# Both input products of every fourth scan state on GpSimd, in a selective-scan network on one Trainium2 core

## The chip, the cores and the metric

One core of a Trainium2 chip runs the whole program. The metric is the device time of one execution in microseconds. VectorE, GpSimd (POOL in the profile), ScalarE (ACT), TensorE (PE) and the DMA queue of SyncE (SP) work side by side and meet at semaphores.

## What is computed

The input is (2, 1024, 128). Four residual stages follow each other, each behind a layer normalisation: a Mamba block, a feed-forward stage with a sine, an attention with the softmax over the queries, and the feed-forward stage again. The change lies in the Mamba block's selective scan over E = 256 channels and 16 states:

```
def _selective_scan(u, delta, A, Bm, Cm, Dp):
    def step(h, inp):
        d_t, B_t, C_t, u_t = inp
        dA = jnp.exp(d_t[..., None] * A)
        h = dA * h + (d_t * u_t)[..., None] * B_t[:, None, :]
        y = jnp.einsum('ben,bn->be', h, C_t)
        return (h, y)
...
x = x + mamba(layernorm(x))
x = x + ffn(layernorm(x))
x = x + attention(layernorm(x))
x = x + ffn(layernorm(x))
```

All arithmetic is float32.

## The kernel before

Channels lie on the 128 partitions in two halves (h = 0, 1), time along the free axis. The scan goes over four chunks of 512 time steps (q = 0 to 3; two chunks make a batch) and in each chunk over 16 states, in four groups of four (i = 0 to 3; r = 0 to 3 is the state in its group). Each state and half is one step of the chain:

- TensorE spreads the state's row of B over the partitions into one PSUM bank (`b_row`, L1297). There is one such bank, so the next row waits until VectorE has used the last (`dbu_ready`).
- ScalarE makes the decay dA = exp(delta A) in PSUM (`decays`, L679), one bank for each half.
- VectorE multiplies the B row by delta u into `dbu` (`drive`, L958), and runs the recurrence as one scan instruction (`scan`, L975) into `hs`. `drive` of a state stands before `scan` of the state ahead of it.
- GpSimd multiplies hs by the C row (`products`, L498) into `prod`; the C rows come from DRAM, spread by DMA (L422).
- TensorE adds `prod` into the sum y with an identity matrix (`y_sum`, L1303), one state behind the scan.

`dbu`, `hs` and `prod` have four slots (`SLOTS`): two states of two halves. A step may write a slot when the step four before it has been used.

One product is an exception already before the change. For r = 3 and h = 1 GpSimd makes `dbu` itself, from B rows that a DMA of 1 MB per chunk spreads into `b_rows` (L418). It does so at the end of `products` of the second state (r = 1), two states ahead, in the last slot (L503):

```
if r == 1:
    b, c = q // NCH, q % NCH
    pool.wait_ge(b_loaded, 16 * (q + 1))
    pool.wait_ge(du_ready, q + 1)
    g.tensor_tensor(dbu[:, SLOTS - 1, :], b_rows[:, i, :], du[:, b, 1, c * CH:(c + 1) * CH], ALU.mult)\
        .then_inc(pool_dbu_ready, 1)
```

SP loads `b_rows` of a chunk just before the last pair of the chunk's C rows (for the first chunk before the second pair), when the former chunk's `pool_dbu_ready` count is full; each of SP's loads of C rows waits for the products that used the place before, and for its own landing.

Every engine works through its own program in order. During chunks 0 and 1 a table (`BESIDE`) puts the preparation of the later chunks behind each state on every engine: the convolution (L1262, copied out by ScalarE at L591), the z projection (L1268, copied at L591, then a SiLU at L618 to L622), the small projection xdb (L1276), dt (L1284, softplus at L589), the splitting of B in three bf16 parts (L928, L932), transposes, norms (GpSimd L449 to L461). On TensorE the order behind a state is: B row of the state after next, `y_sum` of the state before, then the table's matmuls. A feed-forward stage (L1356, L703 to L712, L1011 to L1025, L1364) follows for batch 0, and during chunks 2 and 3 the attention of batch 0 is woven in: scores (L1395), the row maximum on VectorE (L1054), transposes (L1406) and the product with V (L1417). Batch 1 then goes through its own stages without a scan beside them.

Of the kernel before, what the change touches and what calls it, by code (L numbers as in the profile page):

```python
# [23 lines left out]
EH = E // P  # L24
# [124 lines left out]
def build(nc, hidden, norm_w, w_in, conv_w, w_x, w_dt, b_dt, a_log, d_param, w_out,  # L149
          w_q, w_k, w_v, w1, b1, phases, q_real, q_imag, w2, b2, out):  # L150
    with ExitStack() as ctx:
# [188 lines left out]
        def is0(v):  # L340
            return isinstance(v, int) and v == 0
# [17 lines left out]
        def b3_full(k):  # L359

            return xdb[0:B3, cols(k)]

        def xT_of(b):
            return xnT[:, b, KCONV - 1:]
# [17 lines left out]
        def _(sp):  # L382
# [23 lines left out]
            for q in range(BATCH * NCH):  # L406
# [6 lines left out]
                for g in range(NST // 2):  # L413
                    if g == (NST // 2 - 1 if q else 1):
                        if q:
                            sp.wait_ge(pool_dbu_ready, NST // NPT * q)
                        src = bc_dram[b, NPT - 1:NST:NPT, c * CH:(c + 1) * CH].partition_broadcast(P)
                        sp.dma_start(b_rows[:, :, :], src).then_inc(b_loaded, 16)  # L418
# [13 lines left out]
        def _(pool):  # L432
# [50 lines left out]
            ins.then_inc(consts_made, 1)  # L483

            def products(q, i, r):

                k = i * (2 * NPT) + (q * STEPS + 2 * r)
                c_row = flat(c_all[:, bass.ds(i * NPT + r, 1), :])
                for h in range(EH):
                    if h == 0 and r % 2 == 0:  # L490
                        pool.wait_ge(c_loaded, i * 32 + (16 * (q * NST // 2 + r // 2 + 1)))
                    pool.wait_ge(h_ready, k + (h + 1))
                    if not (q == 0 and is0(i) and r < 2):
                        pool.wait_ge(y_added, k + (h + 1 - SLOTS))
                    if not isinstance(i, int):
                        pool.nop(nofuse=True)
                    sl = (2 * r + h) % SLOTS
                    g.tensor_tensor(prod[:, sl, :], hs[:, sl, :], c_row, ALU.mult).then_inc(prod_ready, 1)  # L498
                if r == 1:
                    b, c = q // NCH, q % NCH  # L500
                    pool.wait_ge(b_loaded, 16 * (q + 1))
                    pool.wait_ge(du_ready, q + 1)
                    g.tensor_tensor(dbu[:, SLOTS - 1, :], b_rows[:, i, :], du[:, b, 1, c * CH:(c + 1) * CH], ALU.mult)\  # L503
                        .then_inc(pool_dbu_ready, 1)

# [332 lines left out]
        def _(dve):  # L838
# [109 lines left out]
            def drive(q, i, r):  # L948

                b, c = q // NCH, q % NCH  # L950
                for h in range(EH):
                    if h == 0:
                        dve.wait_ge(B_ready, i * NPT + (q * NST + r + 1))
                    if not (q == 0 and is0(i) and r < 2):
                        dve.wait_ge(h_ready, i * (2 * NPT) + (q * STEPS + 2 * r + h + 1 - SLOTS))
                    if (r, h) == (NPT - 1, 1):
                        continue
                    v_.tensor_tensor(dbu[:, (2 * r + h) % SLOTS, :], ps[:, BB, :], du[:, b, h, c * CH:(c + 1) * CH], ALU.mult)\  # L958
                        .then_inc(dbu_ready, EH if r == NPT - 1 else 1)

            def scan(q, i, r):
# [3 lines left out]
                for h in range(EH):  # L965
                    sl = (2 * r + h) % SLOTS
                    if (r, h) == (NPT - 1, 1):
                        dve.wait_ge(pool_dbu_ready, NST // NPT * q + i + 1)
                    else:
                        dve.wait_ge(dbu_ready, k + (h + 1))  # L970
                    dve.wait_ge(dA_ready, k + (h + 1))
# [250 lines left out]
        def _(pe):  # L1222
# [69 lines left out]
            def b_row(q, i, r):  # L1292

                b, c = q // NCH, q % NCH
                if not (q == 0 and is0(i) and r == 0):
                    pe.wait_ge(dbu_ready, i * (2 * NPT) + (q * STEPS + 2 * r))
                mm(ps[:, BB, :], flat(bsel[:, bass.ds(i * NPT + r, 1), :]), b3[:, b, c * CH:(c + 1) * CH],  # L1297
# [252 lines left out]
```

## Time and profile before

| | |
|---|---|
| time, median of 3 runs (lowest to highest) | 480.39 us (479.71 to 480.62) |
| the profiled execution: time, span | 480.41 us, 478.6 us |
| mean granted TensorE clock | 0.923 of 2.4 GHz |
| busy share of the span: PE, DVE, ACT, POOL | 80%, 77%, 55%, 55% |
| chunks 0 and 1 (from the first scan to the last) | 31.1 to 170.4 us |
| feed-forward stage of batch 0 and the start of the attention | 170.4 to 222.1 us |
| chunks 2 and 3 | 222.1 to 348.6 us |

The busy shares are averages over these stages, which do not have the same limit; the chain of waits of the page spreads over VectorE, TensorE, ScalarE and GpSimd accordingly. In the rows below, a number in brackets behind a row is the engine's idle time before it, and the arrow names what ended it.

### The profile page before, as it was taken

The numbers are of one execution on the slowest core, as the hardware profiler recorded it, in microseconds if no ns is written. First come the engines' busy times: TensorE is split into PE (matmuls) and PEld (weight loads), VectorE is DVE, ScalarE is ACT, GpSimd is POOL, SyncE is SP. The second block draws the span as 40 slices with busy tenths as digits, with TensorE's granted clock in tenths as the row PEclk, the third lists the DMA queues.
The fourth block names the chain that finished last, engine by engine and source line by source line (L and its number), as shares of the span: only waits on it lengthen the run. The fifth ranks groups of instructions, "written<-read, shape, count | busy, mean of one in ns | idle before, by whom it ended". The sixth has DMA issues, their size and how long they took to land. (4 is left out here: it accounts for less than half of the span.)

```text
span 478.6 us, 4884 instructions
## 1 busy us (share of the span) xinstructions
PE 381.1 (80%) x1392; PEld 217.0 (45%) x1392; DVE 370.0 (77%) x626; ACT 261.1 (55%) x460; POOL 261.9 (55%) x273
## 2 busy tenths in 40 slices
PE   1969966969997674846998878987779788799784
PEld 1324422524442223633455435643357666387663
DVE  5899779976598946455999999999928984255466
ACT  2366797743758454625665545444527783433573
POOL 5828847855388793041888767777744605000340
PEclk9979978998998689789999989999979995999989
DMA  6244423340014250000122160000000000000001
GB/s 184 62 118 152 135 91 133 132 131 1 0 49 147 74 176 8 0 0 0 49 84 88 45 170 7 2 0 0 0 1 1 23 0 22 1 2 1 0 1 44
DMA packets 18026, 25.53 MB, mean 53 GB/s; under 512 B 2192, under 2 KB 7120, under 8 KB 18000
## 3 DMA queue, kind: packets, MB, share of 16 engines
q1 hardware_dynamic: 18000, 25.23, 17.3%
q8 instruction: 11, 0.18, 0.2%
q14 instruction: 15, 0.12, 0.1%
HBM read 23.92 MB, written 1.31 MB: 53 GB/s over the span
## 5 line engine op out<-in xcount | busy, mean ns | idle before, releaser
L498 POOL TENSOR_TENSOR prod<-hs,c_all 128x512 f32<-128x512 f32 x128 | 163.3, 1297 | 75.5 <-DVE hs L975 48.0
L1303 PE MATMUL ps<-prod,ident 128*128 128x512 f32 x256 | 133.1, 643 | 8.7 <-DVE y L994 4.6
L679 ACT ACTIVATE ps<-delta,a_sb 128x512 f32<-128x512 f32 x128 | 87.9, 691 | 68.1 <-DVE hs L975 67.3
L958 DVE TENSOR_TENSOR dbu<-ps,du 128x512 f32<-128x512 f32 x112 | 72.0, 677 | 15.9 <-PE ps L1297 15.7
L975 DVE TENSOR_TENSOR_SCAN hs<-ps,state,dbu 128x512 f32<-128x512 f32 x64 | 78.2, 1264 | 6.1 <-issue 6.1
L975 DVE TENSOR_TENSOR_SCAN hs<-ps,dbu 128x512 f32<-128x512 f32 x64 | 74.5, 1204 | 7.6 <-issue 5.4
L1303 PEld LDWEIGHTS ps<-prod,ident 128*128 128x128 f32 x256 | 50.8, 202 | 58.9 <-issue 38.4
L449 POOL TENSOR_TENSOR rstd<-var_eps,minus_half 128x4 f32<-128x4 f32 (+1 forms) x15 | 16.3, 1089 | 101.0 <-DVE var_eps L847 96.6
L1297 PE MATMUL ps<-b,bsel 96*128 96x512 bf16 x64 | 25.7, 402 | 37.1 <-DVE dbu L958 36.0
L1364 PEld LDWEIGHTS ps<-w_sb,u 128*128 128x128 f32 x256 | 35.7, 208 | 19.2 <-DVE u L1025 13.2
L1356 PE MATMUL ps<-xnT,w_sb 128*128 128x512 f32 x64 | 38.9, 704 | 7.0 <-DVE y L994 2.4
L1364 PE MATMUL ps<-w_sb,u 128*128 128x128 f32 x256 | 38.2, 297 | 7.2 <-DVE u L1025 7.2
L1417 PEld LDWEIGHTS ps<-ebuf,delta 128*128 128x128 f32 x256 | 32.5, 200 | 13.2 <-issue 13.2
L1019 DVE SCALAR_TENSOR_TENSOR u<-delta,coef,ps 128x512 f32<-128x512 f32 x32 | 23.8, 745 | 18.5 <-ACT delta L712 18.0
L1417 PE MATMUL ps<-ebuf,delta 128*128 128x128 f32 x256 | 33.1, 285 | 5.8 <-DVE rinv L1062 3.8
L1297 PEld LDWEIGHTS ps<-b,bsel 96*128 96x128 bf16 x64 | 6.2, 97 | 64.6 <-DVE dbu L958 59.1
L1262 PE MATMUL ps<-xnT,wconv 128*128 128x512 f32 x64 | 32.6, 643 | 0.7 <-ACT xnT L591 0.7
L1011 DVE SCALAR_TENSOR_TENSOR s2buf<-s2buf,sbuf_ 128x512 f32<-128x512 f32 x32 | 24.4, 762 | 10.8 <-ACT s2buf L708 10.8
L1054 DVE TENSOR_REDUCE mx<-ps 128x1 f32<-128x1024 f32 x16 | 19.4, 1210 | 15.5 <-PE ps L1395 15.5
L703 ACT ACTIVATE sbuf_<-ps,b_turns 128x512 f32<-128x512 f32 x32 | 21.7, 677 | 15.6 <-PE ps L1356 15.4
L731 ACT ACTIVATE zs<-ps,negm 128x1024 f32<-128x1024 f32 x16 | 17.8, 1115 | 21.9 <-DVE negm L1056 21.9
L461 POOL TENSOR_SCALAR xn<-x_tok,rstd,shift 128x128 f32<-128x128 f32 x48 | 24.1, 515 | 7.1 <-PE ps L1238 6.0
(126 smaller groups left out, 526.2 us busy)
## 6 DMA issues: line engine op xcount, KB each, us to landing
c_all<-bc_scratch SPq DMA_DIRECT2D x32, 512.0 KB, 3.7
b_rows<-bc_scratch SPq DMA_DIRECT2D x4, 1024.0 KB, 8.6
out_dram<-x_tok SPq DMA_DIRECT2D x4, 256.0 KB, 2.3
x_tok<-ttn_a_hidden_states_dram SPq DMA_DIRECT2D x2, 256.0 KB, 2.8
hs<-in_L_attn_a_conv_w_dram SPq DMA_DIRECT2D x1, 512.0 KB, 4.4
x_tok<-ttn_a_hidden_states_dram SPq DMA_DIRECT2D x1, 512.0 KB, 4.0
w_sb<-in_L_ffn_W_dram SPq DMA_DIRECT2D x2, 256.0 KB, 3.7
win_sb<-in_L_attn_a_W_in_dram SPq DMA_DIRECT2D x1, 256.0 KB, 3.5
```

The costliest lines, as they stand in the source:

```text
L461: ins = g.tensor_scalar(xn[:, t, :], x_of(b)[:, t, :], rstd[:, t:t + 1], shift[:, t:t + 1], ALU.mult, ALU.add)
L498: g.tensor_tensor(prod[:, sl, :], hs[:, sl, :], c_row, ALU.mult).then_inc(prod_ready, 1)
L679: s.activation(ps[:, DA + h, :], delta[:, b, h, c * CH:(c + 1) * CH], ACT.Exp, scale=a_sb[:, h, bass.ds(i * NPT + r, 1)]).then_inc(dA_read ...
L958: v_.tensor_tensor(dbu[:, (2 * r + h) % SLOTS, :], ps[:, BB, :], du[:, b, h, c * CH:(c + 1) * CH], ALU.mult)\
L975: v_.tensor_tensor_scan(hs[:, sl, :], ps[:, DA + h, :], dbu[:, sl, :], initial, ALU.mult, ALU.add)\
L1011: v_.scalar_tensor_tensor(part[:, sl, :], whole[:, sl, :], ROUND, turn[:, sl, :], ALU.subtract, ALU.subtract)\
L1262: ins = mm(ps[:, bank, :], wconv_v[:, tap, h, :], xnT[:, b, tap + c * CH:tap + (c + 1) * CH], start=(tap == 0), stop=(tap == KCONV - 1))
L1297: mm(ps[:, BB, :], flat(bsel[:, bass.ds(i * NPT + r, 1), :]), b3[:, b, c * CH:(c + 1) * CH], start=True, stop=True).then_inc(B_ready, 1)
L1303: mm(ps[:, YY + h, :], ident[:, :], prod[:, (2 * r + h) % SLOTS, :], start=is0(i) and r == 0, stop=True, skip_group_check=True).then_inc(y ...
L1356: mm(ps[:, UP[(U - units[0]) % 3], :], w1_v[:, U % FC, :], xT_of(b)[:, cols(h)], start=True, stop=True).then_inc(hid_in_psum, 1)
L1364: ins = mm(ps[:, SUM[g_ % 2], i * D:(i + 1) * D], act_sb[:, U % SLOTS, i * P:(i + 1) * P], w2_sb[:, f, :], start=(f == 0 and i == 0), stop ...
L1417: ins = mm(ps[:, bank, 0:D], pT[:, par, i, :], vt[:, i, :], start=(i == 0), stop=(i == TILES - 1))
```

## The change

For r = 3 GpSimd makes both halves of `dbu`, in slots 2 and 3. Each of the two stands in front of one of the two products of the second state (`fourth_state`, called in `products` behind the wait for the scan whose slot it reuses); the wait for `b_loaded` is now in front of the first of them. VectorE has no `drive` for r = 3, TensorE no `b_row`; the counts of `B_ready`, `dbu_ready` and `pool_dbu_ready` are changed to match, with `b_rows_of` counting three B rows per group.

```diff
+        def b_rows_of(q, i, r):
+            return (NPT - 1) * (NST // NPT * q + i) + r
...
                         if q:
-                            sp.wait_ge(pool_dbu_ready, NST // NPT * q)
+                            sp.wait_ge(pool_dbu_ready, EH * NST // NPT * q)
...
+            def fourth_state(q, i, h):
+                b, c = q // NCH, q % NCH
+                if h == 0:
+                    pool.wait_ge(b_loaded, 16 * (q + 1))
+                    pool.wait_ge(du_ready, q + 1)
+                g.tensor_tensor(dbu[:, SLOTS - EH + h, :], b_rows[:, i, :], du[:, b, h, c * CH:(c + 1) * CH], ALU.mult)\
+                    .then_inc(pool_dbu_ready, 1)
...
                     pool.wait_ge(h_ready, k + (h + 1))
+                    if r == 1:
+                        fourth_state(q, i, h)
                     if not (q == 0 and is0(i) and r < 2):
                         pool.wait_ge(y_added, k + (h + 1 - SLOTS))
...
-                if r == 1:
-                    b, c = q // NCH, q % NCH
-                    pool.wait_ge(b_loaded, 16 * (q + 1))
-                    pool.wait_ge(du_ready, q + 1)
-                    g.tensor_tensor(dbu[:, SLOTS - 1, :], b_rows[:, i, :], du[:, b, 1, c * CH:(c + 1) * CH], ALU.mult)\
-                        .then_inc(pool_dbu_ready, 1)
...
             def drive(q, i, r):
                 b, c = q // NCH, q % NCH
+                if r == NPT - 1:
+                    return
                 for h in range(EH):
                     if h == 0:
-                        dve.wait_ge(B_ready, i * NPT + (q * NST + r + 1))
+                        dve.wait_ge(B_ready, b_rows_of(q, i, r) + 1)
...
-                    if (r, h) == (NPT - 1, 1):
-                        continue
...
-                        .then_inc(dbu_ready, EH if r == NPT - 1 else 1)
+                        .then_inc(dbu_ready, 1)
...
-                    if (r, h) == (NPT - 1, 1):
-                        dve.wait_ge(pool_dbu_ready, NST // NPT * q + i + 1)
+                    if r == NPT - 1:
+                        dve.wait_ge(pool_dbu_ready, EH * (NST // NPT * q + i) + h + 1)
                     else:
-                        dve.wait_ge(dbu_ready, k + (h + 1))
+                        dve.wait_ge(dbu_ready, EH * b_rows_of(q, i, r) + h + 1)
...
             def b_row(q, i, r):
                 b, c = q // NCH, q % NCH
+                if r == NPT - 1:
+                    return
                 if not (q == 0 and is0(i) and r == 0):
-                    pe.wait_ge(dbu_ready, i * (2 * NPT) + (q * STEPS + 2 * r))
+                    pe.wait_ge(dbu_ready, EH * b_rows_of(q, i, r))
```

The order on GpSimd in the first group of the first chunk, before (products of h and C at L498, the one dbu product at L503, a root of the norms at L449):

```order
L498 TENSOR_TENSOR prod<-hs,c_all 128x512 x4
L503 TENSOR_TENSOR dbu<-b_rows,du 128x512
L498 TENSOR_TENSOR prod<-hs,c_all 128x512 x2
L449 TENSOR_TENSOR rstd<-var_eps,minus_half 128x8
L498 TENSOR_TENSOR prod<-hs,c_all 128x512 x4
```

and after the change (products at L513, dbu at L495, the root at L453):

```order
L513 TENSOR_TENSOR prod<-hs,c_all 128x512 x2
L495 TENSOR_TENSOR dbu<-b_rows,du 128x512
L513 TENSOR_TENSOR prod<-hs,c_all 128x512
L495 TENSOR_TENSOR dbu<-b_rows,du 128x512
L513 TENSOR_TENSOR prod<-hs,c_all 128x512 x3
L453 TENSOR_TENSOR rstd<-var_eps,minus_half 128x8
L513 TENSOR_TENSOR prod<-hs,c_all 128x512 x4
```

The two products of the second state, which stood behind those of the first, now each have a dbu product ahead of them.

TensorE in the same group, from the z projection on, before (z at L1268, B rows at L1297, sums of products at L1303, the convolution of the next chunk at L1262, the D term at L1309):

```order
L1268 MATMUL ps<-xnT,win_sb 128x512 x2
L1297 MATMUL ps<-b,bsel 128x512
L1303 MATMUL ps<-prod,ident 128x512 x2
L1262 MATMUL ps<-xnT,wconv 128x512 x2
L1297 MATMUL ps<-b,bsel 128x512
L1309 MATMUL ps<-u,diag_d 128x512
L1303 MATMUL ps<-prod,ident 128x512 x2
L1262 MATMUL ps<-xnT,wconv 128x512 x2
```

and after (z at L1277, sums at L1314, the convolution at L1271, B rows at L1308, the D term at L1320):

```order
L1277 MATMUL ps<-xnT,win_sb 128x512 x2
L1314 MATMUL ps<-prod,ident 128x512 x2
L1271 MATMUL ps<-xnT,wconv 128x512 x2
L1308 MATMUL ps<-b,bsel 128x512
L1320 MATMUL ps<-u,diag_d 128x512
L1314 MATMUL ps<-prod,ident 128x512 x2
L1271 MATMUL ps<-xnT,wconv 128x512 x2
```

The fourth state's B row ahead of the first sum is gone; the second sum, over the second state's products, keeps its place ahead of the next convolution matmuls.

## Rows read from the trace of the kernel before

**Rows 1.** Page, groups of instructions: line, engine, names, count | busy us, mean ns | idle before.
```profile
L498 POOL TENSOR_TENSOR prod<-hs,c_all 128x512 f32<-128x512 f32 x128 | 163.3, 1297 | 75.5 <-DVE hs L975 48.0
...
L958 DVE TENSOR_TENSOR dbu<-ps,du 128x512 f32<-128x512 f32 x112 | 72.0, 677 | 15.9 <-PE ps L1297 15.7
```
**Rows 2.** Busy us by engine in one group of chunk 2: PE, PEld, DVE, ACT, POOL, clock.
```profile
252.47:267.25 14.78, 12.64 (x48) 6.82 (x48) 14.74 (x20) 8.60 (x20) 11.44 (x11) 1.00 0.21 71
```
**Rows 3.** VectorE's timeline in that group: start us, us, instruction.
```profile
259.48 0.69 DVE L958 TENSOR_TENSOR dbu<-ps,du 128x512 f32<-128x512 f32 x1
260.09 2.33 DVE L975 TENSOR_TENSOR_SCAN hs<-ps,dbu 128x512 f32<-128x512 f32 x2
```
**Rows 4.** VectorE's timeline, seam of chunks 2 and 3, and chunk 3's second group.
```profile
281.41 1.29 DVE L958 TENSOR_TENSOR dbu<-ps,du 128x512 f32<-128x512 f32 x2 [0.48 <-PE ps L1297]
...
302.11 1.29 DVE L958 TENSOR_TENSOR dbu<-ps,du 128x512 f32<-128x512 f32 x2 [0.59 <-PE ps L1297]
```
**Rows 5.** GpSimd's timeline in the group of rows 2.
```profile
257.18 2.49 POOL L498 TENSOR_TENSOR prod<-hs,c_all 128x512 f32<-128x512 f32 x2 [0.87 <-DVE hs L975]
...
265.06 2.49 POOL L498 TENSOR_TENSOR prod<-hs,c_all 128x512 f32<-128x512 f32 x2 [1.12 <-DVE hs L975]
```
**Rows 6.** Page, DMA issues: count, KB each, us from issue to landing.
```profile
b_rows<-bc_scratch SPq DMA_DIRECT2D x4, 1024.0 KB, 8.6
```
**Rows 7.** GpSimd's timeline, first group of chunk 0.
```profile
35.80 2.50 POOL L498 TENSOR_TENSOR prod<-hs,c_all 128x512 f32<-128x512 f32 x2 [0.85 <-DVE hs L975]
38.75 1.27 POOL L503 TENSOR_TENSOR dbu<-b_rows,du 128x512 f32<-128x512 f32 x1 [0.46 <-DMA b_rows<-bc_scratch]
```
**Rows 8.** TensorE's timeline, chunk 0, first and second group.
```profile
40.61 1.88 PE L1303 MATMUL ps<-prod,ident 128*128 128x512 f32 x4
...
52.21 0.38 PE L1297 MATMUL ps<-b,bsel 96*128 96x512 bf16 x1
```
**Rows 9.** ScalarE's timeline, second group of chunk 0.
```profile
56.06 0.58 ACT L591 COPY zs<-ps 128x512 f32<-128x512 f32 x1 [0.27 <-PE ps L1268]
...
62.13 0.69 ACT L679 ACTIVATE ps<-delta,a_sb 128x512 f32<-128x512 f32 x1
```
**Rows 10.** GpSimd's timeline, last group of chunk 0.
```profile
89.26 2.49 POOL L498 TENSOR_TENSOR prod<-hs,c_all 128x512 f32<-128x512 f32 x2 [0.87 <-DVE hs L975]
```
**Rows 11.** TensorE's timeline, last group of chunk 0.
```profile
92.16 1.88 PE L1303 MATMUL ps<-prod,ident 128*128 128x512 f32 x4
```
**Rows 12.** VectorE's timeline, first state of chunk 1.
```profile
99.67 1.29 DVE L958 TENSOR_TENSOR dbu<-ps,du 128x512 f32<-128x512 f32 x2 [2.31 <-PE ps L1297]
```
**Rows 13.** GpSimd's timeline, third group of chunk 1.
```profile
144.33 2.94 POOL L498 TENSOR_TENSOR prod<-hs,c_all 128x512 f32<-128x512 f32 x2 [1.46 <-DVE hs L975]
```
**Rows 14.** TensorE's timeline, third group and end of chunk 1.
```profile
147.02 1.88 PE L1303 MATMUL ps<-prod,ident 128*128 128x512 f32 x4
...
172.94 1.81 PE L1303 MATMUL ps<-prod,ident 128*128 128x512 f32 x2 [0.56 <-POOL prod L498]
```
**Rows 15.** ScalarE's timeline, third group of chunk 1.
```profile
149.80 0.69 ACT L589 ACTIVATE delta<-ps,bdt_sb 128x512 f32<-128x512 f32 x1 [0.50 <-PE ps L1284]
```
**Rows 16.** Busy us by engine at the end of chunk 1, as in rows 2.
```profile
163.95:178.87 14.92, 11.91 (x24) 4.76 (x22) 8.67 (x8) 9.72 (x12) 14.91 (x10) 0.80 0.47 138
```
**Rows 17.** VectorE's timeline, two additions to x_tok.
```profile
184.86 0.68 DVE L1001 TENSOR_TENSOR x_tok<-y,x_tok 128x512 f32<-128x512 f32 x1
...
342.03 2.39 DVE L1001 TENSOR_TENSOR x_tok<-y,x_tok 128x512 f32<-128x512 f32 x1
```
**Rows 18.** TensorE's timeline, B rows behind idle time, chunks 1 and 3.
```profile
152.21 0.39 PE L1297 MATMUL ps<-b,bsel 96*128 96x512 bf16 x1 [2.45 <-DVE dbu L958]
...
330.45 0.39 PE L1297 MATMUL ps<-b,bsel 96*128 96x512 bf16 x1 [1.50 <-DVE dbu L958]
```
**Rows 19.** Busy us by engine and clock, as in rows 2, two other stretches.
```profile
152.77:156.19 3.42, 2.96 (x4) 0.67 (x2) 2.33 (x2) 2.90 (x5) 2.64 (x5) 0.50 0.39 141
286.00:347.00 61.00, 51.93 (x206) 28.53 (x204) 59.97 (x88) 29.95 (x46) 45.08 (x44) 1.00 0.02 5
```

## The prediction

> **What bounds the kernel now.** I read the page's groups of instructions first, then the busy time of one group of four states, then the order of each engine around the moved work. The groups give the prices: a dbu product on VectorE is 677 ns, a product of h and C on GpSimd 1297 ns, and there are 112 and 128 of them [rows 1]. In a steady group of the third chunk VectorE is busy 14.74 of 14.78 us, GpSimd 11.44 and TensorE 12.64, at a granted clock of 1.00 [rows 2]. So VectorE alone sets the pace there. In this group the product that the change takes from VectorE starts at 259.48, and the scan behind it at 260.09 [rows 3]: it costs 0.61 us of the pace.
>
> The first and second chunk are different: the next layer's work is woven in beside the scan, and long stretches there end with a wait for TensorE or ScalarE. That is where the change has to be judged, because TensorE takes its work in program order, and what stands behind a sum of products waits with it.
>
> **What is removed.** VectorE loses 16 products (one in each of 16 groups; it had already left the other half to GpSimd), TensorE 16 rows of B. If all 16 counted, 16 x 0.61 = 9.8 us would go. They count only where VectorE sets the pace, in the third and fourth chunk, 8 groups: 4.9 us at most. Two of these are cut. At the seam of the two chunks and in the fourth chunk's first group VectorE itself waits for a B row from TensorE, 0.48 and 0.59 us [rows 4], so most of what it saves just before is waited there. I write off one and a half of the eight: 6.5 x 0.61 = 4.0 us gained, between 3.5 and 4.9.
>
> **What is added to GpSimd.** It gets 16 more products of 1.27 us, so a group of 11.44 busy us becomes 12.7, still under 14.78 - 0.61 = 14.17 [rows 2]. The order matters more. Today the second state's two products run back to back from 257.18, and GpSimd is idle 1.12 us before the fourth state's [rows 5]. Afterwards four instructions stand in that place: dbu, product, dbu, product. They end 4 x 1.24 = 4.96 us after the start in place of 2.49: the second product comes 2.5 us later, the next state's products 1.2. In a steady group the idle 1.12 us and the scan's own spacing take that up, and VectorE needs those slots of h only two states later. So there it costs nothing; without the idle time it would cost up to 1.2 us a group.
>
> The wait for the 1 MB of B rows also moves in front of the products. It is 8.6 us from issue to landing [rows 6], and SP issues it for the next chunk behind products that now end up to 2.5 us later. At the start of a later chunk this may hold GpSimd between 0 and 2.5 us. I take 0, since the group concerned is one whose gain is already written off.
>
> **What the later products cost in the first two chunks.** TensorE's sum over the second state's products is followed in its queue by the woven-in matmuls. There are four places where this reaches the scan.
>
> First group: GpSimd did the second state's products at 35.80 and only then waited for the B rows, until 38.75 [rows 7]. Now it waits before them. The four instructions run from 38.75, so the second product ends at 38.75 + 4.96 = 43.7. TensorE began that sum at 40.61, its second half 0.86 us later at 41.47 [rows 8]. It will begin at 43.75: 2.3 us later. TensorE shows no idle time from there up to the z projection, where ScalarE waits for it at 56.06, goes on through two tables and two SiLUs and makes the next decay at 62.13 [rows 9]. One B row less on that way, 0.38 us long at 52.21 and overlapped by its neighbour, returns some 0.2 us [rows 8]. **+2.1**, between 1.5 (if ScalarE finds part of its work to do in the wait) and 2.3.
>
> Last group of the first chunk: the four instructions run from 89.26 [rows 10] and end at 94.2. The second half of the sum was due at 92.16 + 0.86 = 93.02 [rows 11]. TensorE is late by 1.2 us, and VectorE waits 2.31 us for the B row at the end of this very queue [rows 12]. **+1.2**, between 0.6 and 1.3.
>
> Third group of the second chunk: the four run from 144.33, where one product is already stretched (2.94 us for two), and end at 149.3 to 149.8 [rows 13]. The half sum was due at 147.02 + 0.86 = 147.88 [rows 14]; the dt matmul behind it is late by 1.5 to 1.9, and ScalarE's last softplus waits for exactly that matmul [rows 15], with the decay of the next scan behind it. **+1.7**.
>
> End of the second chunk: GpSimd is busy 14.91 of 14.92 us from 163.95 on [rows 16], and TensorE waits for its product at 172.94 [rows 14] before the feed-forward stage can start. One more instruction there is **+1.25**, between 1.2 and 1.3. VectorE's 0.61 us in these eight groups ends in the same waits, so I give it nothing.
>
> **The sum.** 2.1 + 1.2 + 1.7 + 1.25 = 6.25 us lost, 4.0 gained: +2.25 us on the profiled execution's 480.41, which is 0.02 from the median of the runs. **Forecast 482.7 us**, slower. At the bounds (lost 4.8 to 6.8, gained 3.5 to 4.9) it is 480.3 to 483.7.
>
> **A rule weighed against this.** VectorE's x_tok addition L1001, both of whose inputs lie in SBUF, takes 0.68 us at 184.86 and 2.39 us at 342.03, where GpSimd is multiplying [rows 17]. Some nine such instructions stand inside the scan loops (L928, L932, L936, L1001). If half of them met one of the new GpSimd products and waited some 0.6 us more, that is 9 / 2 x 0.6 = 2.7 us: a rival. The Trainium skill ("SBUF — State Buffer", Who interferes with whom) says that a VectorE instruction with two SBUF inputs and a GpSimd instruction that reads SBUF lock each other out for a whole instruction. These two rows agree; by that rule the sum would be 485.4.
>
> **The rivals.**
> 1. *TensorE's clock falls in the first group.* TensorE would idle there twice, close together: from 40.61 to the first product's end at 41.2, and 1.7 us more up to the second's. For it: after an idle 2.45 us at 152.21 the granted clock was 0.50 (1.2 of 2.4 GHz) for 3.42 us [rows 18, 19]. Against: after 1.50 us at 330.45 it stayed at 1.00 [rows 18, 19]. The longest single gap is nearer to 1.50, so the forecast has none. A fall as long as that one costs half of 3.42 us: 484.4. Chance 0.13.
> 2. *The locked port*, as above: 485.4. For it the 2.39; against it, most of these instructions already meet a GpSimd product today. Chance 0.07.
> 3. *Faster: TensorE's lag is hidden.* If the matmuls behind the late sums had some 1.5 us to spare, the first three losses (5.0 us) vanish, the 1.25 stays because no idle time is left there, and the 4.0 decides: 480.4 - 2.75 = 477.7. It decides from the point where losses fall under 4.0 us in all. For it: most of the third and fourth chunk surely gets faster. Against: TensorE is named as what ended the wait in each of these places [rows 9, 12, 15]. Chance 0.15.
> 4. *It cancels*, losses between 3 and 5 us: 480.4. That includes that the moved products are late for their own scans; they stand two states ahead of them, so I see no sign of it. Chance 0.09.
>
> **How the numbers follow.** The forecast itself has 0.56. Times within 0.2% (0.96 us, about what a measurement of this kernel can tell from no change) are the fourth rival: 0.09. Faster 0.15, slower 0.56 + 0.13 + 0.07 = 0.76. The range goes from 479.8, which leaves out only the faster case, to 485.6, which takes in both slower rivals: about 0.17 is left out.
>
> **What would show it.** Right: steady groups of the third chunk of 14.17 us in place of 14.78; the decay that started at 62.13 later by about 2 us; a TensorE gap released by GpSimd in front of the second half of the second state's sum in the first group, the fourth, and the seventh; the sum that started at 172.94 later by some 6 us, and the end of the kernel later by less than that. Wrong: that decay still at 62.1, or TensorE without such gaps; or groups of the third chunk that stay at 14.78, with VectorE waiting for GpSimd.

## The result and the profile after

| | before | after |
|---|---|---|
| time, median (lowest to highest), same chip | 480.05 us (478.29 to 480.62) | 484.86 us (483.64 to 487.42) |
| ratio, 95% interval | | 1.0114 (1.0085 to 1.0142) |
| the profiled execution: time, span | 480.41, 478.6 us | 483.64, 481.8 us |
| mean granted TensorE clock | 0.923 | 0.928 |

The change is slower: 4.8 us by the medians, 3.2 us by the profiled executions. (Here and below the ratios leave disturbed executions out, so they can differ from the quotient of the medians.) The page's groups show the moved work, and where the idle time went (line numbers are now some ten higher):

```profile
L513 POOL TENSOR_TENSOR prod<-hs,c_all 128x512 f32<-128x512 f32 x128 | 163.5, 1300 | 40.1 <-DVE hs L984 19.8
L1314 PE MATMUL ps<-prod,ident 128*128 128x512 f32 x256 | 138.3, 657 | 27.1 <-POOL prod L513 20.3
...
L967 DVE TENSOR_TENSOR dbu<-ps,du 128x512 f32<-128x512 f32 x96 | 61.2, 678 | 19.8 <-PE ps L1308 19.6
...
L495 POOL TENSOR_TENSOR dbu<-b_rows,du 128x512 f32<-128x512 f32 x32 | 41.1, 1283 | 24.1 <-DVE hs L984 24.1
```

VectorE has 96 products in place of 112 at an unchanged price [rows 1]; TensorE's sums of products now stand idle for 20.3 us behind GpSimd's products.

In the third chunk the gain came as forecast. The same group as in [rows 2], busy time by engine:

```profile
258.31:272.49 14.18, 12.34 (x47) 6.69 (x47) 14.15 (x19) 8.54 (x20) 12.62 (x12) 1.00 0.21 75
```

It takes 14.18 us against 14.78. In the first two chunks the loss stands where it was looked for. First group, GpSimd's, TensorE's and ScalarE's timelines (start us, us, instruction, idle time before it):

```profile
39.09 1.27 POOL L495 TENSOR_TENSOR dbu<-b_rows,du 128x512 f32<-128x512 f32 x1 [4.00 <-DVE hs L984]
40.32 1.26 POOL L513 TENSOR_TENSOR prod<-hs,c_all 128x512 f32<-128x512 f32 x1
41.55 1.26 POOL L495 TENSOR_TENSOR dbu<-b_rows,du 128x512 f32<-128x512 f32 x1
...
41.64 1.12 PE L1314 MATMUL ps<-prod,ident 128*128 128x512 f32 x2 [1.11 <-POOL prod L513]
44.09 1.12 PE L1314 MATMUL ps<-prod,ident 128*128 128x512 f32 x2 [1.32 <-POOL prod L513]
...
64.64 0.69 ACT L688 ACTIVATE ps<-delta,a_sb 128x512 f32<-128x512 f32 x1
```

GpSimd starts at 39.09 in place of the second state's products at 35.80 [rows 7]; the sum begun at 40.61 [rows 8] comes in two halves at 41.64 and 44.09, and the decay of 62.13 [rows 9] at 64.64, 2.5 us late. GpSimd's first row names the scan as what ended its wait; in e2 below, where a dbu product stands in the same place, the row names the landing of the B rows. The last group of the first chunk and the third group of the second (TensorE, VectorE, ScalarE):

```profile
97.00 1.12 PE L1314 MATMUL ps<-prod,ident 128*128 128x512 f32 x2 [1.30 <-POOL prod L513]
...
103.75 1.29 DVE L967 TENSOR_TENSOR dbu<-ps,du 128x512 f32<-128x512 f32 x2 [2.31 <-PE ps L1308]
...
154.18 1.13 PE L1314 MATMUL ps<-prod,ident 128*128 128x512 f32 x2 [1.32 <-POOL prod L513]
...
156.21 0.69 ACT L598 ACTIVATE delta<-ps,bdt_sb 128x512 f32<-128x512 f32 x1 [2.49 <-PE ps L1293]
```

VectorE's product of 99.67 [rows 12] stands at 103.75, 4.1 us late, and ScalarE's softplus of 149.80 [rows 15] at 156.21, 6.4 us late.

Two things in the fourth chunk were not forecast. In its first group TensorE waits 3.26 us for VectorE's gate, runs at a granted clock of 0.50 (1.2 of 2.4 GHz) right after, and VectorE waits for its product with V (L1428); in its last group VectorE's addition to x_tok takes 4.22 us. TensorE, VectorE, two stretches with the clock in the third column from the end, VectorE again:

```profile
287.95 1.88 PE L1314 MATMUL ps<-prod,ident 128*128 128x512 f32 x4
...
294.81 2.71 PE L1314 MATMUL ps<-prod,ident 128*128 128x512 f32 x4 [3.26 <-DVE y L1003]
297.32 2.92 PE L1428 MATMUL ps<-ebuf,delta 128*128 128x128 f32 x16
...
300.35 0.35 DVE L1077 SCALAR_TENSOR_TENSOR x_tok<-ps,rinv,x_tok 128x128 f32<-128x128 f32 x1 [1.85 <-PE ps L1428]
...
291.55:294.81 3.26, 0.00 (x1) 0.00 (x0) 3.26 (x5) 1.38 (x2) 0.48 (x1) 1.00 0.81 206
295.93:299.35 3.42, 3.42 (x13) 2.40 (x12) 2.56 (x3) 2.59 (x4) 3.42 (x4) 0.50 0.00 0
...
346.86 4.22 DVE L1010 TENSOR_TENSOR x_tok<-y,x_tok 128x512 f32<-128x512 f32 x1
```

The kernel before, at the same two instructions of the fourth chunk's first group, waits less and keeps the clock [rows 19]. But its clock fell in this group too, only earlier: it was 0.50 from 282.48 to 285.89, at the seam. The sum at 283.15 took 3.24 us there, in place of the change's 1.88 at 287.95, so TensorE was done later and its wait for the gate was shorter:

```profile
282.48:285.89 3.41, 3.13 (x5) 1.50 (x6) 3.41 (x5) 1.38 (x2) 1.87 (x2) 0.50 0.93 202
...
283.15 3.24 PE L1303 MATMUL ps<-prod,ident 128*128 128x512 f32 x4
...
289.84 1.98 PE L1303 MATMUL ps<-prod,ident 128*128 128x512 f32 x4 [1.51 <-DVE y L994]
...
294.03 0.32 DVE L1068 SCALAR_TENSOR_TENSOR x_tok<-ps,rinv,x_tok 128x128 f32<-128x128 f32 x1
```

**Where each profile stands.** For every run below, the table gives how late five scans and the end of the span are against the profile of before, in us, each run counted from its own first scan. The scans are the third state of the second chunk's last group (165.56 in before), the first of the third chunk (222.13) and of the fourth (282.62), the fourth state of that chunk's first group (295.47), and its last state (346.19); the span ends at 478.6. Each row is one execution and not the median: the profiled one took 480.64 us in e9 (median 487.05), 488.39 in e1 (486.12) and 490.95 in e2 (486.92).

| run | 165.56 | 222.13 | 282.62 | 295.47 | 346.19 | end |
|---|---|---|---|---|---|---|
| the change | +5.7 | +6.8 | +4.8 | +6.2 | +6.5 | +3.1 |
| before again (e8) | +0.1 | +0.1 | +0.1 | +0.2 | +0.2 | +0.1 |
| two behind (e1) | +0.1 | +3.4 | +4.0 | +6.6 | +6.9 | +7.7 |
| one in front (e2) | +5.0 | +6.5 | +9.3 | +10.7 | +10.0 | +10.3 |
| sum behind (e7) | +1.1 | +2.8 | +0.8 | +2.2 | +2.4 | +2.6 |
| rows earlier (e4) | +6.4 | +8.8 | +6.7 | +8.1 | +8.4 | +5.6 |
| change, filled (e9) | +5.1 | +6.3 | +4.3 | +4.0 | +4.4 | -0.1 |
| two chunks (e3) | -1.0 | -1.3 | -3.3 | -1.9 | -1.6 | -4.7 |
| two chunks again (e12) | -0.7 | -1.0 | -3.0 | -1.6 | -1.3 | -4.5 |
| rows unread (e5) | -1.1 | -1.5 | -3.5 | -2.1 | -1.8 | -1.4 |
| add moved (e6) | -0.4 | -0.7 | -2.7 | -1.3 | -2.2 | -4.2 |
| seven groups (e10) | -0.3 | -0.2 | -2.2 | -2.5 | -3.4 | -3.4 |
| seven, filled (e11) | -0.7 | -1.1 | -3.1 | -3.4 | -4.3 | -4.4 |

Kernels whose first two chunks hold the same instructions in the same order (before, e3, e5, e6, e10 to e12) differ by up to 1.1 us at the end of the second chunk and 1.5 us at the third chunk's first scan; less than that proves nothing.

### The profile page after: what moved, and what is told of

Read it like the earlier page. It is cut to its first block, busy times and chain, and to the rows that moved or that the text cites. A ratio compares the mean times of both kernels' runs of the same rounds, so it can differ in the third digit from the quotient of the medians.

```text
span 481.8 us, 4790 instructions
## 1 busy us (share of the span) xinstructions
PE 376.6 (78%) x1376; PEld 213.4 (44%) x1376; DVE 364.6 (76%) x610; ACT 260.5 (54%) x460; POOL 281.2 (58%) x289
## 4 chain that ended last, share of the span: by engine, by line
PE 24%; DVE 20%; POOL 9%; ACT 7%; issue 5%; DVEq 0%; POOLq 0%; ACTq 0%
DVE hs L984 8%; PE ps L1314 5%; PE ps L1428 4%; PE ps L1406 4%; POOL prod L513 3%; DVE u L1028 3%; POOL xn L465 3%; PE ps L1367 2%; PE ps L1417 2%; PE ps L1395 2%; ACT delta L721 2%; DVE dbu L967 2%; ACT ps L688 2%; DVE s2buf L1020 2%; DVE mx L1063 1%
## 5 line engine op out<-in xcount | busy, mean ns | idle before, releaser
L513 POOL TENSOR_TENSOR prod<-hs,c_all 128x512 f32<-128x512 f32 x128 | 163.5, 1300 | 40.1 <-DVE hs L984 19.8
L1314 PE MATMUL ps<-prod,ident 128*128 128x512 f32 x256 | 138.3, 657 | 27.1 <-POOL prod L513 20.3
L1314 PEld LDWEIGHTS ps<-prod,ident 128*128 128x128 f32 x256 | 50.3, 206 | 88.8 <-POOL prod L513 46.7
L967 DVE TENSOR_TENSOR dbu<-ps,du 128x512 f32<-128x512 f32 x96 | 61.2, 678 | 19.8 <-PE ps L1308 19.6
L453 POOL TENSOR_TENSOR rstd<-var_eps,minus_half 128x4 f32<-128x4 f32 (+1 forms) x15 | 16.5, 1100 | 98.0 <-DVE var_eps L856 93.9
L495 POOL TENSOR_TENSOR dbu<-b_rows,du 128x512 f32<-128x512 f32 x32 | 41.1, 1283 | 24.1 <-DVE hs L984 24.1
L1367 PE MATMUL ps<-xnT,w_sb 128*128 128x512 f32 x64 | 37.7, 685 | 7.1 <-DVE y L1003 2.5
L1375 PEld LDWEIGHTS ps<-w_sb,u 128*128 128x128 f32 x256 | 34.6, 202 | 19.4 <-DVE u L1034 12.3
L1375 PE MATMUL ps<-w_sb,u 128*128 128x128 f32 x256 | 36.7, 289 | 7.6 <-DVE u L1034 7.6
L1308 PE MATMUL ps<-b,bsel 96*128 96x512 bf16 x48 | 19.3, 401 | 26.9 <-DVE dbu L967 25.9
L1428 PEld LDWEIGHTS ps<-ebuf,delta 128*128 128x128 f32 x256 | 32.0, 197 | 11.1 <-issue 11.1
L1428 PE MATMUL ps<-ebuf,delta 128*128 128x128 f32 x256 | 32.4, 281 | 3.0 <-issue 2.2
L1271 PE MATMUL ps<-xnT,wconv 128*128 128x512 f32 x64 | 32.2, 635 | 0.7 <-ACT xnT L600 0.7
```

The lines of the kernel that those rows point to most:

```text
L495: g.tensor_tensor(dbu[:, SLOTS - EH + h, :], b_rows[:, i, :], du[:, b, h, c * CH:(c + 1) * CH], ALU.mult)\
L1314: mm(ps[:, YY + h, :], ident[:, :], prod[:, (2 * r + h) % SLOTS, :], start=is0(i) and r == 0, stop=True, skip_group_check=True).then_inc(y ...
L1367: mm(ps[:, UP[(U - units[0]) % 3], :], w1_v[:, U % FC, :], xT_of(b)[:, cols(h)], start=True, stop=True).then_inc(hid_in_psum, 1)
L1375: ins = mm(ps[:, SUM[g_ % 2], i * D:(i + 1) * D], act_sb[:, U % SLOTS, i * P:(i + 1) * P], w2_sb[:, f, :], start=(f == 0 and i == 0), stop ...
L1428: ins = mm(ps[:, bank, 0:D], pT[:, par, i, :], vt[:, i, :], start=(i == 0), stop=(i == TILES - 1))
```

## The experiments

Theory A: the loss is the order, that is products, sums and woven-in matmuls that come later. Rival B: the amount of GpSimd's work. C, D and F concern TensorE's clock, P and E VectorE's addition. Ratios are to the kernel before on the same chip, with 95% intervals. The diffs are written without the switches that select a variant.

**Order or amount: e1, e2, e7, e3.** e1 puts both dbu products behind the second state's products:

```diff
-                    if r == 1:
-                        fourth_state(q, i, h)
...
+                if r == 1:
+                    for j in range(EH):
+                        fourth_state(q, i, j)
```

> Both dbu products stay GpSimd's in all four chunks, but stand behind the second state's two products of h and C. Theory A (the loss is the order: the second state's products come later, and TensorE's queue and the B rows' wait with them): TensorE's idle time released by GpSimd before the second state's sum goes, the first, fourth and seventh group lose nothing, the groups of the third chunk stay at 14.2 us; what is left is some 0.6 us at the end of the second chunk and up to 1.8 us at the end of the fourth: 476.5 to 478.5 us. Theory B (the amount of GpSimd's work, by its busy time or by shutting VectorE out of SBUF): as the change, 484 to 486 us. Theory C (TensorE's clock): as the change wherever the mean granted clock is again 0.92 to 0.93.

Measured: 486.12 us (480.06 to 488.39), 1.0112 (1.0056 to 1.0167). The time is a miss, the place a hit: at the end of the second chunk the scans are 0.1 us late, not 5.7, with every added instruction still there. By the time alone B and C did better (C forecast a time like the change's at a mean clock of 0.92 to 0.93; it is 0.921 here), but for the first two chunks the place speaks against both. TensorE runs through without a gap at the sum that had waited twice:

```profile
40.74 1.88 PE L1337 MATMUL ps<-prod,ident 128*128 128x512 f32 x4
42.46 1.88 PE L1294 MATMUL ps<-xnT,wconv 128*128 128x512 f32 x4
```

The time is lost behind that point. GpSimd now makes the third state's products late instead, and at the end of the second chunk TensorE waits 4.86 us for them; from there to the third chunk's first scan 3.4 us go, and the next state loses 2.7 us more, in a stretch with a mean clock of 0.66:

```profile
173.82 2.93 PE L1337 MATMUL ps<-prod,ident 128*128 128x512 f32 x3 [4.86 <-POOL prod L531]
...
222.00:232.00 10.00, 6.84 (x20) 3.73 (x18) 6.00 (x8) 3.75 (x7) 0.00 (x0) 0.66 0.00 0
```

e2 keeps the split of before and moves GpSimd's one product forward:

```diff
+                    if r == 1 and h == 0:
+                        pool.wait_ge(h_ready, k + EH)
+                        fourth_state(q, i, 1)
...
-                if r == 1:
-                    fourth_state(q, i, 1)
```

> The split of the kernel before (one dbu GpSimd's, one VectorE's, a B row in every state), but GpSimd's one dbu stands in front of the second state's two products, not behind them. No instruction more or less on any engine. Theory A: the products end 1.3 us later than before, about half of what the change did; the first group loses about 1.1 us, the fourth 0.6, the seventh 1.0, nothing is gained: about 482.7 us (481.7 to 484). Theory B: the same amount of work, so 480.0 us, within 0.5.

Measured: 486.92 us (484.82 to 490.95), 1.0181 (1.0141 to 1.0221). No engine has an instruction more, and the end of the second chunk is 5.0 us late: rival B cannot explain that. A had the sign and half the size; the added wait also holds the first product until both scans of the state have run. GpSimd and TensorE in the first group, where the sum stood at 40.61, and a later stretch:

```profile
39.40 1.27 POOL L509 TENSOR_TENSOR dbu<-b_rows,du 128x512 f32<-128x512 f32 x1 [4.22 <-DMA b_rows<-bc_scratch]
...
41.95 2.35 PE L1337 MATMUL ps<-prod,ident 128*128 128x512 f32 x4 [0.97 <-POOL prod L531]
...
228.06:234.89 6.83, 5.73 (x13) 3.33 (x13) 4.32 (x6) 1.28 (x3) 0.00 (x0) 0.50 0.00 0
```

In that stretch, in the third chunk's second state, e2 loses 2.7 us more, as e1 does.

e7 leaves the change as it is and swaps TensorE's order behind it:

```diff
                 if state_n in (2, 3):
                     y_of_u(q, state_n - 2)
+                if q < NCH and r == 2:
+                    beside(NST * q + state_n)
...
                     scan_state(q, n // NPT, n % NPT)
-                    beside(NST * q + n)
+                    if n % NPT != 2:
+                        beside(NST * q + n)
```

> The change, with TensorE's queue reordered in the first two chunks: in every third state of a group the woven-in matmuls stand ahead of the sum over the second state's products, not behind it. Theory A (the loss of the first two chunks is work queued behind that late sum): TensorE's gaps before this sum shrink from 1.1 to 1.3 us to under 0.5, the scans at the end of the second chunk are late by at most 2 us in place of 6.4: 480 us (479 to 482). Theory B (GpSimd's amount of work): 485 us.

Measured: 484.39 us (476.60 to 488.63), 0.9991 (0.9938 to 1.0044); the ratio rests on three of the nine executions, and the quotient of the medians is 1.006, so the time is a miss. The scans are 1.1 us late at the end of the second chunk in place of 5.7. In the third group of that chunk the sum no longer waits (it stood at 1.32 us idle):

```profile
150.57 1.13 PE L1316 MATMUL ps<-xdb,wdt_sb 128*128 128x512 f32 x2 [1.35 <-ACT delta L619]
151.54 1.88 PE L1337 MATMUL ps<-prod,ident 128*128 128x512 f32 x4
```

So the loss up to the end of the second chunk is shown from both sides: without the lateness it goes (e1), with the lateness but nothing queued behind the sum most of it goes (e7), and lateness alone makes it (e2). The executions of e7 spread over 12 us with a mean clock of 0.914 to 0.941; the profiled one lost again behind the second chunk.

e3 takes the change into the third and fourth chunk alone; `shared` stands for the split of before:

```diff
+        def shared(q, i):
+            return q < NCH
...
-                if r == NPT - 1:
+                if r == NPT - 1 and not shared(q, i):
                     return
```

> The change in the third and fourth chunk alone; the first two chunks as before. Theory A: scans at the start of the third chunk at the times of before, then 0.6 us less for each group there; the fourth chunk's first group loses 2 us to the late B rows and the last VectorE addition beside GpSimd's products up to 1.8: 479.0 us (478 to 480.5). Theory B (each of GpSimd's added instructions costs wherever it stands): half of the change's loss, about 482.4 us.

Measured: 475.29 us (473.49 to 478.48) against 478.73, 0.9926 (0.9901 to 0.9951); again, as e12, 476.67 against 480.15, 0.9927 (0.9901 to 0.9952). It beats both kernels. Expected was 1 us of gain, measured are 3.4: a miss in the size. Of the 4.7 us at the end of e3's profile, 1.3 stand there at the third chunk's first scan, up to which its instructions are those of before; the two changed chunks add 0.4, and 3.0 come behind the scans. In e12 it is 1.0, 0.4 and 3.2.

> The two-chunk version again, on the chip of these runs: 0.993 of the kernel before (0.990 to 0.995), with the wait of 1.8 us in the fourth chunk's first group and the addition of 4.2 us in its last.

**The fourth chunk's first group: e4, e5, e9.** e4 asks for the B rows one C pair earlier:

```diff
-                    if g == (NST // 2 - 1 if q else 1):
+                    if g == (NST // 2 - 2 if q else 1):
```

> The change, with the B rows of the second to fourth chunk asked for one C pair earlier in SP's queue. Theory A: they land some 3 to 4 us sooner, GpSimd's gap of 2.83 us in the fourth chunk's first group goes and with it the 2.0 us that the scan lost there: about 482.9 us (482 to 484). Theory B: 484.9 us, as the change; that gap is filled and the time comes back later.

Measured: 485.28 us (483.52 to 486.84), 1.0137 (1.0104 to 1.0171). GpSimd's idle time before its first dbu there fell from 2.83 to 0.99 us, and VectorE waits for the product with V as before:

```profile
293.35 1.27 POOL L509 TENSOR_TENSOR dbu<-b_rows,du 128x512 f32<-128x512 f32 x1 [0.99 <-DVE hs L1007]
...
301.20 0.35 DVE L1100 SCALAR_TENSOR_TENSOR x_tok<-ps,rinv,x_tok 128x128 f32<-128x128 f32 x1 [1.84 <-PE ps L1451]
```

The late B rows are not the cause; theory A falls at this place. e8 showed that the kernel before keeps its order of events:

> The kernel before, once more, for a second profile of it: 478.7 us; theory D expects the clock at 1.00 behind the gate of the fourth chunk's first group again, and a gap near 1.5 us in front of it.

Measured: 481.25 us against 481.29, 1.0003 (0.9975 to 1.0032); the gap before the gate's sum is 1.52 us, the clock behind it 1.00. e5 puts the missing row of each changed group back into e3, unread:

```diff
                 if r == NPT - 1 and not shared(q, i):
+                    mm(ps[:, BB, :], flat(bsel[:, bass.ds(i * NPT + r, 1), :]), b3[:, b, c * CH:(c + 1) * CH],
+                       start=True, stop=True)
                     return
```

> The two-chunk version (the change in the third and fourth chunk alone, 475.3 us), with the B rows of the fourth states spread by TensorE again in these chunks, though nobody reads them. In every version that leaves them out TensorE waits 3.26 us for the gate in the fourth chunk's first group (1.51 in the kernel before), its granted clock is at 0.50 right after, and VectorE waits 1.8 us for the attention's product. Theory D (the missing B row lengthens TensorE's idle time, and its clock falls): the gap is back near 1.5, the clock stays at 1.00 there, the scan behind gains 2.0 us: 473.4 us (472.5 to 474.5). Theory A in the form of the prediction's later B rows on GpSimd: 475.3, no change.

Measured: 479.50 us (478.06 to 482.66), 0.9975 (0.9949 to 1.0001). Theory D in this form falls: TensorE still waits 3.05 us, and VectorE 1.84. The last scan stands where e3 has it (-1.8 and -1.6), but the end at -1.4 in place of -4.7: what e3 gets behind the scans does not come from them. e9 puts 13 such rows into the change, in this one group (`(q, i) == (2 * NCH - 1, 0)`):

```diff
+                    for _ in range(13):
+                        mm(ps[:, BB, :], flat(bsel[:, bass.ds(i * NPT + r, 1), :]), b3[:, b, c * CH:(c + 1) * CH],
+                           start=True, stop=True)
                     return
```

> The change, with 13 unread B rows of 0.22 us put into TensorE's queue in the fourth chunk's first group, right ahead of the sum that waits for the gate: they fill most of its idle 3.26 us. One unread row alone had left 3.05 us idle and the fall of the clock in place. Theory D, second form (TensorE idles there longer than before, its granted clock falls to 0.50 right after, and the attention's product comes too late for VectorE): idle time under 0.7 us, clock 1.00 behind it, VectorE's wait of 1.8 us gone, the next scan 1.9 us sooner against the group's start; 1 to 2 us off the change's time. Rival F (the product is late because of its place in the queue, whatever the clock): the wait stays at 1.8 us.

Measured: 487.05 us (480.64 to 489.69), 1.0120 (1.0070 to 1.0170). TensorE, VectorE and the stretch around them:

```profile
294.39 1.98 PE L1343 MATMUL ps<-prod,ident 128*128 128x512 f32 x4 [0.45 <-DVE y L1026]
296.21 1.95 PE L1457 MATMUL ps<-ebuf,delta 128*128 128x128 f32 x16
...
298.26 0.35 DVE L1100 SCALAR_TENSOR_TENSOR x_tok<-ps,rinv,x_tok 128x128 f32<-128x128 f32 x1 [0.20 <-PE ps L1457]
...
295.60:299.70 4.10, 4.10 (x23) 2.72 (x21) 3.90 (x6) 2.59 (x4) 4.10 (x4) 1.00 0.00 2
```

With the idle time filled the clock stays at 1.00, the product with V takes 1.95 us in place of 2.92, and VectorE's wait is 0.20 in place of 1.85 us: the fall of the clock is the cause there, and rival F falls. Across the seam and this group (from 282.62 to 295.47 in the table) the change loses 1.4 us, e9 gains 0.3. The time as a whole didn't follow (1 to 2 us less than the change were expected): the executions spread over 9 us.

A gap of 3.26 us alone does not decide it. e10, which has no filling, has that gap too and no fall, and its wait is 0.20 us:

```profile
288.71 1.98 PE L1330 MATMUL ps<-prod,ident 128*128 128x512 f32 x4 [3.26 <-DVE y L1019]
...
288.60:292.00 3.40, 3.29 (x18) 2.34 (x19) 3.37 (x5) 1.90 (x3) 3.29 (x3) 1.00 0.10 40
```

All nine other profiles with an unfilled gap of 3.05 to 3.26 us there have the fall. One is e2, where TensorE has all the B rows of before, so the long gap is not the missing row's doing; before and e8, with a short one, are the two whose clock had fallen at the seam. What chooses the place of the fall stays open.

**The addition: e6, e10, e11.** e6 moves the fourth chunk's `add_mamba` in e3 from the last group to the third:

```diff
-                            if r == 2:
-                                add_mamba(q - 1)
...
+                        if q > NCH and (i, r) == (2, 3):
+                            add_mamba(q - 1)
```

> The two-chunk version (475.3 us), with VectorE's addition of the third chunk's result to x_tok moved from the last group of the fourth chunk, where GpSimd multiplies without a pause, to the end of the third group. Theory P (VectorE is shut out while GpSimd's instructions with SBUF inputs run back to back): the addition takes 0.7 to 2.4 us in place of 4.2, the last scans come 1.8 to 3.5 us sooner: 472 to 473.8 us. Theory E (the end is set by GpSimd's products, the addition only fills the time): 475.3 us.

Measured: 475.66 us (474.38 to 477.39) against 481.29, 0.9888 (0.9851 to 0.9924). The addition takes 0.88 us, and a VectorE instruction that is otherwise 0.17 us long is held in the last group instead:

```profile
327.98 0.88 DVE L1033 TENSOR_TENSOR x_tok<-y,x_tok 128x512 f32<-128x512 f32 x1
...
342.65 2.32 DVE L877 TENSOR_SCALAR var_eps<-mv 128x4 f32<-128x4 f32 x1
...
341.23 3.72 POOL L531 TENSOR_TENSOR prod<-hs,c_all 128x512 f32<-128x512 f32 x3
```

The last scan comes 0.9 us sooner than in e12 against before, not 1.8 to 3.5: much of the wait has moved to the next instruction that GpSimd can shut out. By the ratio e6 is 0.4% ahead of e3 and e12, with overlapping intervals and on another chip, so whether the 0.9 us reached its end stays open. e10 leaves the fourth chunk's last group as before instead, e11 adds the 13 rows of e9 to that:

```diff
-            return q < NCH
+            return q < NCH or (q, i) == (2 * NCH - 1, NST // NPT - 1)
```

> The two-chunk version with the fourth chunk's last group left as in the kernel before: seven groups are changed. Theory P (GpSimd's added product there lengthens the row of instructions that shuts VectorE out): the addition takes 2.4 us again in place of 4.2, the last scans lose nothing more than the kernel before, so they come 1.84 - 0.6 = 1.2 us sooner than in the two-chunk version. The time: 1 us under it, with TensorE's clock in the later stages as a spread of some 2 us.

> Seven groups as in the run before, and the 13 unread B rows in the fourth chunk's first group. Theories D and P together: the scan at the end of the fourth chunk some 5 us sooner than in the kernel before (7 x 0.6 = 4.2, the seam and its 0.6 us lost, noise of 1 us), 2 us sooner than without the filling; 3 us under the two-chunk version if the later stages pass it on.

Measured: e10 478.30 us (475.68 to 479.99), 0.9951 (0.9926 to 0.9975); e11 477.14 us (475.55 to 478.68), 0.9936 (0.9911 to 0.9962); e12 on this chip 476.67 us. The addition in e10, and in e12:

```profile
339.69 2.39 DVE L1026 TENSOR_TENSOR x_tok<-y,x_tok 128x512 f32<-128x512 f32 x1
```
```profile
339.42 4.19 DVE L1033 TENSOR_TENSOR x_tok<-y,x_tok 128x512 f32<-128x512 f32 x1
...
339.96:346.79 6.83, 6.12 (x13) 3.45 (x14) 6.66 (x13) 2.72 (x4) 4.45 (x6) 0.50 0.00 0
```

Theory P is right about the price, and the last scan is 2.0 us sooner in e10 than in e12, 3.0 us in e11. None of it reaches the end (expected were 1 and 3 us less than e12, measured are 1.6 and 0.5 us more): e12 has made up for it by then (-1.3 at the last scan, -4.5 at the end), e10 keeps its -3.4. In e12 TensorE's half-clock stretch lies beside the long addition; in before it begins behind the addition, at 347.33, when TensorE has the attention's end to do. e5, with e12's scans, has 0.50 from 346.07 to 356.31, past the attention's end, and gets nothing back. That this is why is argued from the rows; no run shifted the clock there alone. For the end of e10 and e11, theory E had the better outcome; its reason, that GpSimd's products set the end, was not shown.

## Why the prediction was right, and where it was off

The direction and the range held (484.86 in 479.8 to 485.6), and so did the cause in the first two chunks: the change was 6.8 us late at the third chunk's first scan, against 6.25 in the sum. The size was short, 2.25 us against 4.8 by the medians. That the profiled execution, 483.64, came within 1 us of the 482.7 is luck: of the 4.0 us of gain 0.3 was left at the last scan (8 x 0.6 gained, some 4.5 lost again), and 3.4 us that the sum didn't have came back behind it.

- **The gain** of 0.61 us a group is right: 0.60 in each of the eight groups. The write-off of one and a half groups was wrong as put. No group lost its gain to a B row; the seam took 0.3 us, the fourth chunk's first group gave up 2.0 in one wait, and its second 0.3 (the row at 302.11 [rows 4], which the prediction put into the first, stands there).
- **First group, +2.1:** 2.5 us at the decay of 64.64; the second half sum at 44.09 in place of the 43.75 worked out. The rows, the queue and the release are those named.
- **Last group of the first chunk, +1.2:** VectorE's lateness grew from 2.5 to 4.1 us, 1.6.
- **Third group of the second chunk, +1.7:** mis-sized. The softplus is 6.4 us late, the scans just before it 3.8: 2.6 us. Before it, TensorE's wait for a product in front of the xdb matmuls, a place the prediction didn't list, cost 0.6 net of that group's gain. In all three the half sum was priced from GpSimd's four instructions alone; they also start later when the state before was late.
- **End of the second chunk, +1.25:** 0.6 us, half.
- **Late B rows, 0:** right as a price, by e4, but the group was then treated as settled. The 2.0 us it lost came from TensorE's clock, the mechanism of the first rival, which I had placed in the first group only and weighed by [rows 18]; [rows 19] begin just behind the fall at the seam.
- **The locked port** (second rival): it cost scan time at one place, 4.22 against 2.39 us [rows 17], 1.8 us, and that was given back. The Trainium skill ("SBUF — State Buffer", Who interferes with whom) says that a VectorE instruction with two SBUF inputs, or in a two-port mode, and a GpSimd instruction that reads SBUF block each other; the addition (4.22 and 0.88 us) and the `tensor_scalar` (2.32 and 0.17 us) agree, though no run shows in which mode the latter ran, and the four statistics instructions, 0.84 us together beside GpSimd's products in e6, were not held. By the Trainium skill the loser waits for a whole instruction; here it waited for three in a row (last section), and the measurement decides.
- **What the sum left out:** the scans end 6.5 us late, the span 3.1. TensorE's clock in the stages behind the scan gives back 3.4 us in this execution. By the positions of VectorE's instructions against the last scan, 2.1 us come right behind it, where the product with V took 3.75 us at half clock in before and 2.02 in the change. The half-clock stretch of 10.24 us at 395.12 in before, worth 2.5 us, has no counterpart in the change, which holds 1.00 from 353.96 to 459.77; 1.2 us are lost again on the way. But before again (e8) lacks the stretch as well, so these 2.5 us are not the change's doing. Product with V in before and in the change; clock in before, in the change and in e8:

```profile
348.83 3.75 PE L1417 MATMUL ps<-ebuf,delta 128*128 128x128 f32 x16 [3.79 <-DVE rinv L1062]
```
```profile
355.50 2.02 PE L1428 MATMUL ps<-ebuf,delta 128*128 128x128 f32 x16 [0.78 <-DVE rinv L1071]
```
```profile
395.12:405.36 10.24, 8.81 (x26) 6.15 (x27) 4.65 (x16) 3.16 (x5) 6.31 (x14) 0.50 0.09 26
```
```profile
353.96:459.77 105.81, 88.15 (x485) 65.07 (x484) 65.65 (x158) 58.09 (x96) 33.27 (x53) 1.00 0.02 6
```
```profile
355.55:457.95 102.40, 85.07 (x464) 62.99 (x465) 66.43 (x154) 57.50 (x95) 31.84 (x50) 1.00 0.02 6
```

The change's profile is of the quickest of its four executions; two of the others took 2.3 and 3.8 us more.

## What to carry to other kernels

When work is moved to an engine with idle time, ask for every stage what the next engine in the chain waits for and what is queued there behind that wait; placing the work behind it kept the first two chunks on time (e1), but only until the next product came late. The same edit gained 0.6 us a group where VectorE set the pace and lost 6 us where TensorE had other work queued behind the delayed sum. Applied to half the chunks it beat both kernels, but most of that margin came behind the scans, so it does not measure the gain of the edit. Compare kernels of this kind by the position of landmarks in the trace as well as by the time, since a fall of the clock that has moved can add or return 2 to 3 us far from the edit.

## What the runs showed of the hardware

VectorE's addition was not held for one GpSimd instruction but for a whole back-to-back row: it began at 346.86 with three products running until 350.53 and ended at 351.08. In e6 it got in at 327.98, inside a row of four products, and took 0.88 us; that row took 5.40 us in place of 4.96. GpSimd's rows, of the change and of e6:

```profile
346.81 3.72 POOL L513 TENSOR_TENSOR prod<-hs,c_all 128x512 f32<-128x512 f32 x3
```
```profile
324.59 5.40 POOL L531 TENSOR_TENSOR prod<-hs,c_all 128x512 f32<-128x512 f32 x4
```

The kernel before shows both outcomes at one VectorE instruction with two SBUF inputs, in its first profile and in e8:

```profile
357.02 1.35 DVE L1011 SCALAR_TENSOR_TENSOR s2buf<-s2buf,sbuf_ 128x512 f32<-128x512 f32 x1 [3.97 <-ACT s2buf L708]
```
```profile
358.44 3.80 DVE L1011 SCALAR_TENSOR_TENSOR s2buf<-s2buf,sbuf_ 128x512 f32<-128x512 f32 x1 [3.97 <-ACT s2buf L708]
```

What decides who gets in is open. Where TensorE's clock falls matters as much as that it falls: in before it was 0.50 at the seam of the third and fourth chunk, where no wait of VectorE grew by it; in the change it was 0.50 behind the gate's sum, and the scan lost 2 us. With work that nobody reads in front of that sum (e9, e11) it did not fall there; in e10 it did not fall there without such work either.
